# Fetching two FFN weights in pieces behind the attention traffic, with four buffers for v and a new instruction order

## What was changed

The up and down weights of the second FFN leave the list of early loads. Each is fetched in four pieces of 256 KB by new items of SyncE's order: the four of up can be placed once k of tile 1 is spread, the four of down once k of tile 2 is spread. The gate weight stays with the early loads. `vs` gets four buffers in place of two, so that `v_out` of tile t waits for the write of tile t - 4. The rank tables are all new, so that the order on every engine differs; the filler matmuls, which only keep TensorE busy, go from 16 to 12.

```diff
+VW = 4
+PIECES = 4
...
-    "v_out": ("act", 0.35, ["project_qkv"], [("v_write", R)]),
+    "v_out": ("act", 0.35, ["project_qkv"], [("v_write", VW)]),
...
-FILLERS = {("turn_q_1", 5): 5, ("ffn_down2", 5): 4, ("turn_q_0", 6): 2, ("turn_q_1", 7): 5}
+FILLERS = {("turn_q_1", 5): 3, ("ffn_down2", 5): 3, ("turn_q_0", 6): 1, ("turn_q_0", 7): 5}
...
-TILE_RANK = [0, -30.75, 85.75, 67.25, -36.75, 71.25, 85.75, 54.75]
-WEIGHT_RANK = [-4.5, 289.5, 5.5, 405, 133.5, 270]
+TILE_RANK = [0, -43.5, 89, 87.5, -5.5, 101, 98.25, 99.5]
+WEIGHT_RANK = [0, 305.5, -12, 535.5, 212, 96.5]
...
+    nodes["add_out", last - 1][2].append(("turn_q_1", last))
...
+    for i in range(2 * PIECES):
+        nodes["fetch", i] = ("sp", 0.5, [("spread_k", 1 + i // PIECES)], WEIGHT_RANK[4 + i // PIECES] - 400)
...
-        free = [("loaded", f"weight_{TERNARY[i][0]}")]
+        free = [("loaded", f"weight_{TERNARY[i][0]}")] if i < 4 else [("fetch", PIECES * (i - 3) - 1)]
...
-        vs = sb("vs", [P, R, 4, NH // 4, HD + 1])
+        vs = sb("vs", [P, VW, 4, NH // 4, HD + 1])
...
             load_weight(3, gate_w)
-            load_weight(4, upper_w)
-
-            sp.wait_ge(qkv_integer, HC)
-            load_weight(5, down2_w)
+
+            def fetch(i):
+
+
+                w, piece = 4 + i // PIECES, i % PIECES
+                if w == 5:
+                    sp.wait_ge(qkv_integer, HC)
+                _, c, m = TERNARY[w]
+                src = (upper_w if w == 4 else down2_w).rearrange("(c p) m -> p c m", p=P)
+                dst = raw_weight(w).rearrange("p (c m) -> p c m", c=c)
+                if c < PIECES:
+                    chunks, cols = slice(piece // 2, piece // 2 + 1), slice(piece % 2 * m // 2, (piece % 2 + 1) * m // 2)
+                else:
+                    chunks, cols = slice(piece * c // PIECES, (piece + 1) * c // PIECES), slice(0, m)
+                sp.dma_start(dst[:, chunks, cols], src[:, chunks, cols]).then_inc(weight_loaded[w], 16)
...
-                             vs[:, t % R].rearrange("p h g d -> p (h g d)")).then_inc(v_written[t % R], 16)
+                             vs[:, t % VW].rearrange("p h g d -> p (h g d)")).then_inc(v_written[t % VW], 16)
...
-                sp.wait_ge(v_written[t % R], 16 * (t // R + 1))
+                sp.wait_ge(v_written[t % VW], 16 * (t // VW + 1))
...
-                act.wait_ge(weight_loaded[i], 16)
+                act.wait_ge(weight_loaded[i], 16 if i < 4 else 16 * PIECES)
...
-                if t >= R:
-
-                    act.wait_ge(v_written[t % R], 16 * (t // R))
-                a.activation(vs[:, t % R, :, :, 0:HD],
+                if t >= VW:
+
+                    act.wait_ge(v_written[t % VW], 16 * (t // VW))
+                a.activation(vs[:, t % VW, :, :, 0:HD],
```

More of the change, by code:

```diff
@@ new lines @@
+TILE_RANK = [0, -43.5, 89, 87.5, -5.5, 101, 98.25, 99.5]
+WEIGHT_RANK = [0, 305.5, -12, 535.5, 212, 96.5]
+CONTEXT_RANK = 28.5
+ENERGY_RANK = [1, 1.5, 1, 6, 0, -7, -0.5, 0]
+URGENT = {"stats1": 18.5, "centre1": -22, "quant_z": 4.5, "turn_z": -1, "project_qkv": -1.5, "rope": 3.5,
+          "rope_add": -7, "v_write": 11, "spread_v": -4, "turn_qk": -2.5, "qk_turned": -154, "spread_k": 10,
+          "scores": -3.5, "shift": 74.5, "turn_p": 3.5, "p_turned": 28.5, "apply_p": -8, "context": -17.5,
+          "quant_c": 9.5, "scale_c": -5.5, "turn_c": 44, "c_turned": 4.5, "project_o": 11.5, "square": 0.5,
+          "rstd2": 97.5, "turn_h": 0.5, "h_turned": 13.5, "ffn_value": 176, "silu": -5, "gated": 12.5,
+          "quant_a": 4, "scale_a": 3, "turn_a": -20, "a_turned": -80.5, "ffn_down": -92.5, "add_down": 16,
+          "square3": 15.5, "rstd3": 18.5, "turn_xln": -44, "xln_turned": -12, "mix": 6.5, "add_mix": -20.5,
[3 rows of a table added]
+          "u_copied": -2, "u_paired": -31, "hadamard_1": 102, "butterfly": 0.5, "largest_q": -24.5,
+          "quant_q_0": -30.5, "quant_q_1": 2, "turn_q_0": -8, "turn_q_1": -26.5, "q_turned_0": 43.5,
+          "ffn_down2": 430, "add_out": -18.5, "rstd1": 6, "scale1": 1.5, "scale_z": -17}
@@ new lines @@
+FOLD_RANK = 11
+SINGLE_RANK = {("stats1", 0): -68.5, ("stats1", 1): 10, ("stats1", 2): -38, ("stats1", 4): 9.5,
[5 rows of a table added]
+               ("quant_z", 2): 19, ("quant_z", 3): 65, ("quant_z", 4): -15, ("quant_z", 5): 105,
+               ("turn_z", 0): 21.5, ("turn_z", 1): 23.5, ("turn_z", 2): 92.5, ("turn_z", 3): -0.5,
+               ("turn_z", 4): 51.5, ("turn_z", 5): -18, ("turn_z", 6): 108, ("turn_z", 7): 3.5,
+               ("z_turned", 0): -128, ("z_turned", 3): 32, ("z_turned", 4): -6.5, ("z_turned", 5): 41.5,
+               ("z_turned", 6): 2, ("z_turned", 7): 82.5, ("project_qkv", 0): -19, ("project_qkv", 2): -57.5,
+               ("project_qkv", 3): -57.5, ("project_qkv", 4): 143.5, ("project_qkv", 5): 1.5,
+               ("project_qkv", 7): -12.5, ("rope", 0): 143, ("rope", 1): 5.5, ("rope", 3): 46.5,
+               ("rope", 5): -38.5, ("rope", 6): 24, ("rope", 7): -3, ("v_out", 2): -16.5, ("v_out", 3): 40.5,
+               ("v_out", 4): 93, ("v_out", 5): 59.5, ("v_out", 6): 5, ("v_out", 7): 1.5, ("rope_add", 1): 12,
+               ("rope_add", 2): -1, ("rope_add", 3): -6, ("rope_add", 4): 28, ("rope_add", 5): 46,
+               ("rope_add", 6): -2.5, ("rope_add", 7): 30, ("v_write", 0): -1.5, ("v_write", 2): 46,
+               ("v_write", 4): -54, ("v_write", 5): 222, ("v_write", 7): -8, ("spread_v", 0): 46.5,
+               ("spread_v", 1): 57, ("spread_v", 2): 12, ("spread_v", 3): 87, ("spread_v", 4): 33.5,
+               ("spread_v", 5): -4, ("spread_v", 6): 49.5, ("spread_v", 7): -15, ("turn_qk", 1): 33,
+               ("turn_qk", 2): -153.5, ("turn_qk", 3): 42.5, ("turn_qk", 4): -1, ("turn_qk", 5): 20.5,
+               ("turn_qk", 6): -64.5, ("turn_qk", 7): -50.5, ("qk_turned", 1): 50.5, ("qk_turned", 2): 20.5,
+               ("qk_turned", 3): -39.5, ("qk_turned", 5): 61.5, ("qk_turned", 6): -156.5,
+               ("qk_turned", 7): 123, ("mask_k", 0): 40.5, ("spread_k", 0): 90.5, ("spread_k", 1): 75,
+               ("spread_k", 3): -3.5, ("spread_k", 4): 149, ("spread_k", 5): 1, ("spread_k", 6): -22.5,
+               ("spread_k", 7): -76.5, ("scores", 0): 0.5, ("scores", 2): -43.5, ("scores", 3): 79.5,
+               ("scores", 4): -40, ("scores", 5): 5, ("scores", 6): -0.5, ("shift", 0): 15.5, ("shift", 1): -1,
+               ("shift", 2): -132.5, ("shift", 3): -1, ("shift", 4): 81, ("shift", 5): 11, ("shift", 6): -3.5,
+               ("shift", 7): -55, ("exp", 0): 25, ("exp", 1): 26, ("exp", 2): 61, ("exp", 3): -136,
+               ("exp", 4): -116, ("exp", 5): -22.5, ("exp", 6): -57.5, ("exp", 7): -3.5, ("turn_p", 2): 7.5,
+               ("turn_p", 3): 153.5, ("turn_p", 4): -74.5, ("turn_p", 6): 166, ("turn_p", 7): -40,
+               ("p_turned", 0): -27.5, ("p_turned", 1): -146.5, ("p_turned", 2): 71.5, ("p_turned", 3): 59,
+               ("p_turned", 4): -19, ("p_turned", 5): -112, ("p_turned", 6): -36.5, ("p_turned", 7): 39,
+               ("apply_p", 0): -50, ("apply_p", 1): 38.5, ("apply_p", 2): 67.5, ("apply_p", 3): 147.5,
+               ("apply_p", 4): 398.5, ("apply_p", 5): 69.5, ("apply_p", 6): -38.5, ("apply_p", 7): -188,
+               ("context", 0): -6.5, ("context", 1): 80, ("context", 2): -97, ("context", 3): -13.5,
+               ("context", 4): 4.5, ("context", 6): 14, ("context", 7): 26, ("quant_c", 0): -90,
+               ("quant_c", 2): -1, ("quant_c", 3): -24.5, ("quant_c", 6): -24.5, ("quant_c", 7): 56,
+               ("scale_c", 0): -37, ("scale_c", 1): -4, ("scale_c", 2): 1, ("scale_c", 3): -59.5,
+               ("scale_c", 4): 183, ("scale_c", 5): -20.5, ("scale_c", 6): -0.5, ("scale_c", 7): -94,
+               ("turn_c", 1): -97.5, ("turn_c", 2): -15.5, ("turn_c", 3): 1.5, ("turn_c", 4): -20.5,
+               ("turn_c", 5): 8, ("turn_c", 6): 45, ("turn_c", 7): 13.5, ("c_turned", 1): -5,
+               ("c_turned", 2): -116, ("c_turned", 3): -6, ("c_turned", 4): -46, ("c_turned", 5): -44.5,
+               ("c_turned", 6): 69.5, ("c_turned", 7): 12.5, ("project_o", 1): -21, ("project_o", 2): -9.5,
+               ("project_o", 3): 69.5, ("project_o", 4): 20.5, ("project_o", 5): 34, ("project_o", 6): 132.5,
+               ("project_o", 7): 32, ("add_o", 1): -0.5, ("add_o", 2): -23, ("add_o", 4): 105,
+               ("add_o", 5): -92.5, ("add_o", 6): 64.5, ("add_o", 7): 32, ("square", 1): 71.5,
+               ("square", 2): 3, ("square", 3): 106, ("square", 4): -29, ("square", 5): 99.5,
+               ("square", 7): -30, ("rstd2", 0): -69.5, ("rstd2", 1): 38, ("rstd2", 2): -125,
+               ("rstd2", 3): 1.5, ("rstd2", 5): 25, ("rstd2", 6): -87.5, ("rstd2", 7): -4, ("turn_h", 0): 35.5,
+               ("turn_h", 1): 37.5, ("turn_h", 2): 26, ("turn_h", 3): -2.5, ("turn_h", 4): 82.5,
+               ("turn_h", 5): 36, ("turn_h", 6): 91, ("turn_h", 7): -16.5, ("h_turned", 0): 13.5,
```

(93 more changed lines are left out.)

126 lines of the change are left out of this document (removed), and 104 rows, old and new, of tables (SINGLE_RANK, URGENT).

## The program it belongs to

```python
# block 1: attention over blocks of 32 tokens, 16 heads of 16, then a gated FFN
qkv = bitlinear(rmsnorm(layernorm(x), attn_norm_w), qkv_w)      # rope on q and k
attn = softmax(where(causal, min, q @ k.T * scale))             # within 32 tokens
x1 = h + bitlinear(attn @ v, o_w)                               # h = layernorm(x)
gate, val = split(rmsnorm(x1, ffn_norm_w) @ ffn_up_w.T)
x = x + x1 + bitlinear(silu(gate) * val, ffn_down_w)
# block 2: x_m = einsum('bln,bmn->blm', layernorm(x), attention of ctx_1024)
x = x + x_m
# block 3, the second FFN; h_bitlinear = act_quant(fwht(.)) @ weight_quant(w).T
gate = h_bitlinear(layernorm(x), w_gate)                        # 1024 x 256
up = h_bitlinear(layernorm(x), w_up)                            # 1024 x 256
x = x + h_bitlinear(silu(gate) * up, w_down)                    # 256 x 1024
```

## Baseline

| | before |
|---|---|
| median of 3 runs | 166.18 us (166.04 to 166.56) |
| profiled execution | 166.11 us, span in the trace 164.3 us |
| TensorE matmul (PE) | 149.4 us busy, 91% |
| VectorE, ScalarE, GpSimd | 132.1, 128.2, 122.4 us busy |
| chain that ended last | PE 75%, DMA 9%, VectorE 6%, ScalarE 5% |
| DMA | 12.51 MB, almost all of the loads in the first 24 us |

### One profiled run, no edit

The page is one execution under the profiler, slowest core; times in us unless marked ns, Lnnn a source line. Parts: engine busy times, 40 slices in busy tenths (PEclk is TensorE's granted clock), DMA queues, the critical chain, the costliest instruction groups (busy, mean ns, idle before and its releaser), DMA issues.

```text
span 164.3 us, 4474 instructions
## 1 busy us (share of the span) xinstructions
PE 149.4 (91%) x1464; PEld 109.5 (67%) x1474; DVE 132.1 (80%) x356; ACT 128.2 (78%) x284; POOL 122.4 (74%) x212
## 2 busy tenths in 40 slices
PE   7686584698999999999999999999999999999993
PEld 7543352576665566667655879465779787889992
DVE  0799999669999695688699649987866899999982
ACT  3329998889999999989987981498978687976460
POOL 8628977978999999845356886976555699798950
PEclk9959999569999999999999999999999999999999
DMA  5999983233124241110000000000000001001014
GB/s 171 392 361 408 399 260 68 55 106 82 42 47 86 53 109 30 52 34 4 2 0 0 4 0 0 2 4 0 0 4 4 0 0 34 2 0 38 0 55 137
DMA packets 13782, 12.51 MB, mean 76 GB/s; under 512 B 5568, under 2 KB 12736, under 8 KB 13632
## 3 DMA queue, kind: packets, MB, share of 16 engines
q1 hardware_dynamic: 13472, 11.45, 22.0%
q10 hardware_dynamic: 288, 0.79, 1.3%
HBM read 9.15 MB, written 2.16 MB: 69 GB/s over the span
## 4 chain that ended last, share of the span: by engine, by line
PE 75%; DMA 9%; DVE 6%; ACT 5%; SPq 2%; issue 1%; DVEq 0%; ACTq 0%
PE banks L1178 33%; PE banks L1163 11%; PE banks L1340 9%; DMA v_scratch<-vs 6%; PE banks L1172 4%; PE banks L1355 4%; DMA context_tables<-in_context 4%; PE banks L1156 2%; PE banks L1320 2%; PE banks L1194 2%; PE banks L1251 2%; PE banks L1269 2%; ACT qkx L961 1%; PE banks L1206 1%; SPq L685 1%
## 5 line engine op out<-in xcount | busy, mean ns | idle before, releaser
L1178 PE MATMUL banks<-up_tables,hT 128*128 128x512 f32 x64 | 30.7, 600 | 0.0
L1340 PE MATMUL banks<-had_tables,uT 128*128 128x128 f32 x128 | 16.7, 276 | 0.0
L1340 PEld LDWEIGHTS banks<-had_tables,uT 128*128 128x128 f32 x128 | 15.7, 192 | 1.3 <-DVE uT L1570 0.8
L1178 PEld LDWEIGHTS banks<-up_tables,hT 128*128 128x128 f32 x64 | 10.9, 190 | 8.3 <-issue 7.9
L848 POOL TENSOR_SCALAR sc<-sc,wscale 128x1 f32<-128x1 f32 x40 | 10.8, 277 | 5.5 <-DVE sc L1438 2.9
L1099 ACT ACTIVATE gu<-banks,sc 128x512 f32<-128x512 f32 x16 | 11.1, 693 | 2.5 <-PE banks L1178 2.4
L982 ACT ACTIVATE qT<-banks 128x512 bf16<-128x512 int16 x15 | 8.7, 595 | 5.1 <-PE banks L1172 4.9
L869 POOL TENSOR_TENSOR gu<-gu,upc 128x512 f32<-128x512 f32 x8 | 10.2, 1275 | 2.4 <-ACT upc L1107 2.4
L886 POOL TENSOR_TENSOR staging<-staging 128x512 f32<-128x512 f32 x7 | 8.9, 1270 | 2.3 <-DVE staging L1570 1.6
L1156 PE MATMUL banks<-ones 128*128 128x128 f32 x60 | 9.6, 323 | 1.0 <-POOL ones L767 1.0
L1156 PEld LDWEIGHTS banks<-ones 128*128 128x128 f32 x60 | 8.9, 234 | 1.0 <-POOL ones L767 1.0
(11 more groups left out here) (179 smaller groups left out, 495.5 us busy)
## 6 DMA issues: line engine op xcount, KB each, us to landing
v_scratch<-vs SPq DMA_DIRECT2D x8, 136.0 KB, 2.4
vd<-v_scratch SPq DMA_DIRECT2D x32, 34.0 KB, 2.0
up_tables<-in_up SPq DMA_DIRECT2D x1, 1025.0 KB, 9.7
uT<-in_gate_w SPq DMA_DIRECT2D x1, 1024.0 KB, 11.3
gu<-in_upper_w SPq DMA_DIRECT2D x1, 1024.0 KB, 13.4
staging<-in_down_w SPq DMA_DIRECT2D x1, 1024.0 KB, 9.6
out<-xs SPq DMA_DIRECT2D x8, 128.0 KB, 1.8
kd<-qkT SPq DMA_DIRECT2D x28, 32.0 KB, 1.8
```

Of the source, the lines that this page charges most:

```text
L1178: last = m(out, left[:, c, :], right[:, c, :], start=(c == 0), stop=(c == chunks - 1))
L1340: last = m(out[:, c * P:(c + 1) * P], uT[:, t % R, chunk, :], had, start=True, stop=True)
```

## A guess before measuring

TensorE was taken as the bound, with gain only where it starves, 18 to 36 us: up to 3.6 us idle plus 3 us clock, together 6.6 us. About half arrives: 166.2 - 3.3 = 162.9 us, range 160.3 to 166.4.

## Measured

The kernel now needs 0.71% more time.

The changed kernel takes 167.17 us (median of 20 runs, 166.68 to 167.98) against 166.14 us for the kernel before (20 runs): a ratio of 1.0071, 95% interval 1.0053 to 1.0089. By that ratio it is slower by about 1.2 us, where 3.3 us less was forecast. Some executions fall into a slower state; ratios are formed without them, medians with them, so that the two can differ a little. The profiled execution has a span of 165.3 us (164.3 before).

A forecast was written before the change was run, and what follows sets the result against it.

The forecast's parts named there:

- the first write of v: Between 18 and 36 us: with 2 MB out of the early queue, this write lands about 3.5 us sooner (6.36 to 2.90).
- the 3.6 us that TensorE waits: Before 36 us: up to 2.3 us idle for v_out and 1.3 us for the up weight's absolute sum go.
- the sum of the up weight: ScalarE's absolute sum, for which TensorE waits 1.3 us before v_out; moving it later removes up to 1.3 us.
- the half-speed clock: Clock at 0.50 at 30 to 32 us, after TensorE stood still; some 6 us at half speed may go, up to 3 us.
- The packed part: From 60 to 160 us TensorE is busy 99.58 of 100 us at full clock, so the change gains little there.
- The opposite side: New gap near 25 us, half-speed stretch kept, pieces add 1 us or more idle later: 167.2 us; chance of slower 0.14.

## Review

### Why the prediction was wrong

The prediction said: with two megabytes out of the early queue the first write of v lands 3.5 us sooner, the 3.6 us that TensorE waits for v_out and for the sum of the up weight go, the half-speed clock behind that gap may go too (up to 3 us), and half of all this, 3.3 us, arrives at the end. Measured: 1.2 us more, not 3.3 us less (ratio 1.0071, 1.0053 to 1.0089). The miss of 4.5 us has two parts: the 3.3 us didn't come, and 1.2 us were added.

**The main cause of the loss** is one place of the new order. GpSimd now folds the norm weight into the up table, 2.23 us, while VectorE computes the scales of z of tiles 1 to 3 (z is the quantised input of the qkv product). Two VectorE operations on three columns, 0.17 us each when free, then take 1.00 and 0.85 us and end with GpSimd's two folds. VectorE's chain feeds the first scores: the first rotation of q and k starts at 18.35 us and the first scores at 27.09 us. With a single swap on GpSimd, z of tile 1 ahead of the fold, the two operations took 0.17 us, the rotation started at 16.88 us, the scores at 26.00 us, and the ratio fell from 1.0071 to 1.0024 (1.0002 to 1.0046): by the middle values about two thirds of the loss, with wide intervals. The swap brought z of tile 1 forward as well, but its qkv product moved by 0.16 us only. The clock doesn't explain the gain: where the mean granted clock was 0.969, the changed kernel took 167.26 us (eight executions) and the one with the swap 166.55 us (nine); up to 0.2 us of this can come from the two being timed at different times, since the kernel before took 166.14 and 165.93 us beside them.

The page "SBUF — State Buffer" of the Trainium skill, section "Who interferes with whom", says that VectorE and GpSimd share a pair of ports as an exclusive lock, that whoever comes first has it for its whole instruction, and that a VectorE operation contends with a GpSimd operation that reads SBUF if it has two inputs there, and can contend if it is of a kind like tensor_scalar that can use both ports. The trace agrees: the two that were held are a TENSOR_SCALAR and a SCALAR_TENSOR_TENSOR inside SBUF, the RECIPROCAL between them, with one input, took 0.18 us beside the fold, and the rotation, which reads one of its two tensors from PSUM, took 0.74 us beside the fold and without it.

**The step that failed: TensorE's idle time was taken for time at the end.** The waits of 2.3 us for v_out and 1.3 us for the sum of the up weight were counted as up to 3.6 us, and half of it kept. The prediction did say that VectorE and ScalarE, nearly saturated, feed TensorE, and halved the gain for it; in fact nothing of it was left. With four v buffers alone, which end the wait for v_out, the kernel before took 0.9996 of its time (0.9953 to 1.0039). The gap did close in the changed kernel, whose first scores start at 27.09 us (30.11 before); but TensorE waits 4.9 us in all for z of the first tiles, where it waited 1.3 us, and at 40 us it has 1.1 us more work left than before. With the old order kept and the two weights fetched late, the first scores also started 2.4 us earlier (27.71 us), and by 41 us it was given back: ScalarE stood still for 3.2 us where the two sums had been, and TensorE then waited 2.13 us for a copy on ScalarE, behind the sum of the up weight. From 16 to 28 us VectorE was busy for 11.5 and ScalarE for 11.7 of 12 us in the kernel before. That their next results were just as late as v_out is the likely reason, and is argued from these figures, not shown by a run of its own.

**The first write of v.** It came sooner, by more than was said, and it was worth nothing. The spread behind it began 1.76 us after the write's issue, where the write alone took 6.36 us before: 4.6 us less, 3.5 forecast. But with the new order kept and the loads put back early, SyncE waited 7.2 us for that write again and the ratio was 1.0073, the same as with the fetches: the write has that much slack under the new order.

**The sum of the up weight.** Moving it was counted as 1.3 us of gain. ScalarE's sums of up and down, about 2.0 us each, ran at 25 and 30 us in the kernel before. Placed at 37.45 and 46.77 us, with the old order kept, they came where ScalarE had little or no time free (19.82 of 20 us busy from 40 to 60 us before, 19.97 then), and the time rose to a ratio of 1.0205 (1.0148 to 1.0261).

**The clock.** The half-speed stretch didn't go; there are two now, from about 19 to 26 and 32.5 to 36 us, so nothing of the 3 us came. But the new one isn't the main cause. With fillers the clock stayed at 1.00 from 20 to 24 us, the mean rose from 0.959 to 0.979, and the ratio was still 1.0056 (1.0022 to 1.0090). The kernel before does run longer at a lower mean clock (165.76 us at about 0.98 in sixteen executions, 166.88 us at about 0.96 in four); in the changed kernel the time was the same at 0.959 and 0.969 (167.15 and 167.26 us in eleven and eight).

**The packed part.** Right: 99.50 of 100 us busy, 99.58 before. The eight pieces brought no new idle time there. The opposite side that the prediction named, 167.2 us, lies next to the 167.17 us measured, and this is in good part luck: its kept half-speed stretch came, its new gap came too, though at 18 to 20 and 28 to 32 us and not near 25 us, but the 1 us of idle time in the packed part, by pieces that delay v and k, didn't.

**What was left out of the sum** is the new order itself. In the sum its effect was nil, though the opposite side names it, and it is the only part of the change that was shown to move the time. That an order can cost this much is shown in the kernel before too: with z of tiles 1 to 3 late on GpSimd and nothing else changed, its ratio was 1.0172 (1.0143 to 1.0200). The change of the fillers (16 to 12, placed anew) was not run by itself.

Open: the last 0.24% (0.02 to 0.46) beside the kernel before. Part of it goes with the clock: where the mean clock was 0.969, the kernel with the swap took 166.55 us and the kernel before 166.35 us (nine and four executions), but the kernel before ran at 0.98 in most of its executions. Putting z of tiles 2 and 3 first as well gave 1.0094, so their place isn't the rest in any simple way.

### What to carry to other kernels

A wait that ends last in a stretch is worth only the distance to the next chain; where VectorE and ScalarE are busy for nearly all of the stretch, look for the time of the next releaser before the gap's size goes into the sum. Work that stands early is not free to move: here the sums of two weights, moved out of TensorE's way, came where their engine had no time free. When a change brings a new instruction order with it, give the order a term of its own. In an order of several engines, keep long GpSimd passes over SBUF away from short VectorE operations that a chain hangs on: three columns took 1.00 us here in place of 0.17.

### What the runs showed of the hardware

A VectorE operation of 0.17 us on 128x3 inside SBUF took 1.00 us, and another 0.85 us, beside GpSimd's TENSOR_SCALAR of 128x1024 in SBUF (1.1 us each), until that pass ended; VectorE's rotations from PSUM (0.74 us) beside the same pass didn't change. In the kernel before with late z, a VectorE multiplication of z (128x256, two inputs in SBUF) started within 0.02 us of the fold and kept its 0.48 us, and there the two folds took 2.51 us in place of 2.23. With a granted clock of 1.00 in place of 0.50 over 4 us of the head, TensorE was busy for 2.91 us in place of 3.79 and waited for longer, and the ratio was 1.0056 in place of 1.0071, inside both intervals.
